# Graph layer with attention: five node pairs in a slot instead of four, with the starts and buffers that follow

**Profile.** The page is one execution under the profiler, slowest core; times in us unless marked ns, Lnnn a source line. Parts: engine busy times, 40 slices in busy tenths (PEclk is TensorE's granted clock), DMA queues, the critical chain, the costliest instruction groups (busy, mean ns, idle before and its releaser), DMA issues. The chain is left out here.

```text
span 1253.1 us, 26980 instructions
## 1 busy us (share of the span) xinstructions
PE 1206.2 (96%) x7635; PEld 1095.9 (87%) x7635; DVE 1071.6 (86%) x3333; ACT 739.0 (59%) x2165; POOL 855.5 (68%) x748
## 2 busy tenths in 40 slices
PE   7799999999999999999999999999999999999983
PEld 6588888888888988889999999999999899999872
DVE  4789888887878878799999999999999999999983
ACT  2544455556555555566666666666666566666661
POOL 1556656566656656656877878778787677878865
PEclk9899999999999999999999999999999999999996
DMA  5899988888888888853445444455454445444311
GB/s 200 271 300 325 313 276 286 275 268 277 278 274 283 266 280 272 275 170 104 119 117 140 124 124 136 132 145 142 123 144 144 134 115 155 146 127 136 115 60 47
DMA packets 113803, 238.61 MB, mean 190 GB/s; under 512 B 31669, under 2 KB 46201, under 8 KB 113656
## 3 DMA queue, kind: packets, MB, share of 16 engines
q1 hardware_dynamic: 85240, 167.55, 40.9%
q0 software_dynamic: 28416, 69.35, 19.5%
HBM read 156.07 MB, written 88.80 MB: 195 GB/s over the span
## 5 line engine op out<-in xcount | busy, mean ns | idle before, releaser
L549 POOL DMA_INDIRECT rows_in<-xrows_dram,slot x308 | 371.4, 1206 | 85.2 <-issue 81.4
L1145 PE MATMUL bank<-w_y,xT 128*128 128x256 f32 x1568 | 371.2, 382 | 16.9 <-DVEq L760 9.0
L1145 PEld LDWEIGHTS bank<-w_y,xT 128*128 128x128 f32 x1568 | 287.3, 191 | 51.5 <-DVEq L760 9.0
L1165 PE MATMUL bank<-w_kv,sd 128*128 128x512 f32 x1176 | 310.9, 400 | 0.0
L577 POOL DMA_INDIRECT out_dram<-area,where x196 | 218.3, 1114 | 60.5 <-issue 56.0
L643 ACT ACTIVATE square<-y 128x256 f32<-128x256 f32 x392 | 159.7, 409 | 168.7 <-DVE var L841 106.7
L1165 PEld LDWEIGHTS bank<-w_kv,sd 128*128 128x128 f32 x1176 | 211.4, 189 | 35.7
L653 ACT CAST sd<-bank 128x512 fp32r<-128x512 f32 x196 | 115.0, 587 | 158.4 <-PE bank L1157 158.4
L1165 PE MATMUL bank<-w_s,sd 128*128 128x256 f32 x1176 | 191.1, 298 | 0.4 <-DVE area L990 0.4
L833 DVE TENSOR_TENSOR y<-bank,bias_s 128x512 f32<-128x512 f32 x196 | 134.2, 685 | 61.9 <-PE bank L1145 61.9
L1165 PE MATMUL bank<-w_q,sd 128*128 128x264 f32 x1176 | 183.0, 291 | 0.0
(11 more groups left out here) (119 smaller groups left out, 1764.7 us busy)
## 6 DMA issues: line engine op xcount, KB each, us to landing
xT<-xt_dram SPq DMA_DIRECT2D x98, 512.0 KB, 4.6
out_dram<-y SPq DMA_DIRECT2D x98, 512.0 KB, 4.1
eT<-et_dram SPq DMA_DIRECT2D x98, 256.0 KB
dst_all<-dst_row_dram SPq DMA_DIRECT2D x49, 256.0 KB
ahead<-rows_in SPq DMA_DIRECT2D x42, 256.0 KB, 5.0
rows_in<-ahead SPq DMA_DIRECT2D x84, 128.0 KB, 2.6
rows_in<-xrows_dram,slot POOLq DMA_INDIRECT x392, 4.3
out_dram<-area,where POOLq DMA_INDIRECT x196
```

Of the source, the lines that this page charges most:

```text
L549: nc.gpsimd.indirect_dma_start(out=rows_in[:, t % RIN, i, :], out_offset=None, in_=xrows, in_offset=bass.IndirectOffsetOnAxis(ap=slot[:, t ...
L1145: ins = nc.tensor.matmul(node_bank(p)[:, i * D:(i + 1) * D], xT[:, u % RX, c, 2 * b + i, :], w_y[:, c, :], start=(c == 0), stop=(c == KC - 1))
L1165: ins = nc.tensor.matmul(to, rows[a][:, c * P:(c + 1) * P], weights[b][:, c, :], start=(first and n == 0), stop=(last and n == len(terms) ...
```

**Starting point.**

| | before |
|---|---|
| time, median of 3 (lowest to highest) | 1254.71 us (1254.36 to 1256.14) |
| profiled execution, its time | 1254.95 us |
| its span | 1253.1 us |
| TensorE matmul busy | 1206.2 us (96%) |
| VectorE busy | 1071.6 us (86%) |
| GpSimd busy | 855.5 us (68%) |
| ScalarE busy | 739.0 us (59%) |
| DMA moved | 238.61 MB, mean 190 GB/s |

**Reference program.**

```python
q = (x @ Wq + bq).reshape(n, H, C)
k = (x @ Wk + bk).reshape(n, H, C)
v = (x @ Wv + bv).reshape(n, H, C)
e = (edge_attr @ We).reshape(-1, H, C)
kj = k[src] + e
alpha = jnp.einsum('ehc,ehc->eh', q[dst], kj) / jnp.sqrt(jnp.float32(C))
ea = jnp.exp(alpha - segment_max(alpha, dst)[dst])
alpha = ea / (segment_sum(ea, dst)[dst] + 1e-16)
msg = (v[src] + e) * alpha[:, :, None]
out = segment_sum(msg, dst).reshape(n, H * C) + (x @ Ws + bs)
return layernorm(x + out)          # H = 8, C = 32, D = 256
```

**Patch.** Each slot holds five node pairs; the fifth stands behind the fourth on every engine (on VectorE behind `share_out` of the next slot). The scatters start at slot 38 instead of 48. `zout` holds 24 rows instead of 36, 36 tiles are gathered ahead instead of 42, still from tile 50 on and every third. The slots of the flag and mark work follow, and two scratch areas that shared the memory of `zout` are laid out anew.

```diff
-RZ = 36
+RZ = 24
-PER_SLOT = 4
+PER_SLOT = 5
-SCATTER_FROM = 48
-LATE = 11
+SCATTER_FROM = 38
-FLAGS_FROM = 8
-MARKS_FROM = 40
+FLAGS_FROM = 10
+MARKS_FROM = 50
-AHEAD, AHEAD_FROM, AHEAD_STEP = 42, 50, 3
+AHEAD, AHEAD_FROM, AHEAD_STEP = 36, 50, 3
...
-        late = flat[:, (RV + RMV + 2 * EG + LATE) * D:]
+        late = flat[:, (RV + RMV) * D:]
...
@@ gpsimd
-                p = pair_at(s - 1, 3)
-                if p is not None:
-                    node_pair(p)
+                for k in (3, 4):
+                    if pair_at(s - 1, k) is not None:
+                        node_pair(pair_at(s - 1, k))
                 gather(s + RIN)
                 for t in range(scattered_by(s - 1), scattered_by(s)):
                     scatter(t)
@@ scalar
-                for at_slot, k in ((s - 1, 3), (s, 0)):
+                for at_slot, k in ((s - 1, 3), (s - 1, 4), (s, 0)):
@@ vector
                 if den_g is not None:
                     share_out(den_g)
+                if pair_at(s - 1, 4) is not None:
+                    node_pair(pair_at(s - 1, 4))
                 messages(s - 7)
@@ tensor
                 pair(3)
+                pair(4)
```

More of the change, by code:

```diff
@@ L168, in build @@
         bias_kvq = flat[:, 0:3 * D]
-        early = flat[:, (RV + RMV + 2 * EG) * D:]
-        marks = early[:, 0:7 * TILES].rearrange("p (n t) -> p n t", t=TILES)
-        assert 7 * TILES <= LATE * D
+        marks = late[:, EDGE_GROUPS * P:EDGE_GROUPS * P + 7 * TILES].rearrange("p (n t) -> p n t", t=TILES)
+        assert EDGE_GROUPS * P + 7 * TILES <= (2 * EG + RZ) * D
         col_i, end_i, inner = marks[:, 0:2].bitcast(I32), marks[:, 2:4].bitcast(I32), marks[:, 4:7]
@@ L339, in extra @@
             if p >= FRONT:
-                n, m = 1 + (p - FRONT - FLAGS_FROM) // 4, (p - FRONT - MARKS_FROM) // 2
-                if p % 4 == 0 and 1 <= n < FLAG_STEPS:
+                n, m = 1 + (p - FRONT - FLAGS_FROM) // PER_SLOT, (p - FRONT - MARKS_FROM) // 2
+                if (p - FRONT) % PER_SLOT == 0 and 1 <= n < FLAG_STEPS:
                     return [("flags", n)]
@@ L350, in build @@
         assert (MARKS_FROM + 6) / PER_SLOT < LAG + 7
-        assert FLAGS_FROM == 2 * PER_SLOT and FLAG_STEPS < LAG + 7 + LATE
+        assert FLAGS_FROM == 2 * PER_SLOT and FLAG_STEPS < LAG
         block = ctx.enter_context(nc.Block())
```

**After the run.** The edit cost 0.9% of the run time.

The changed kernel took 1265.92 us (median, 1265.0 to 1270.03) against 1255.05 us before on the same chips: 1.009 times the time, 95% interval 1.0077 to 1.0104, about 11 us slower. One execution of a kernel of the experiments, the one with 36 rows in `zout`, took 6631 us; it is left out of that kernel's time and ratio.

What follows compares the result with a forecast made beforehand. TensorE was taken to bound both stretches, with moved node pairs summing to zero. 1254.7 us plus 2 us of TensorE waiting behind GpSimd plus 1.4 us from staged tiles ending sooner gave about 1258 us, range 1251 to 1264.

Steps and rivals of the forecast that it cites:

- the forecast loss: Whole kernel: 2 us of TensorE waiting plus 1.4 us from tiles staged ahead ending 18 slots sooner, on top of 1254.7.
- where the node pairs end: Slots 38 to 45: GpSimd has 5.23 us of work per 4.30 us, so TensorE waits an estimated 2 us.
- the late stretch: After the last tile staged ahead: 18 slots more at 4.38 us a slot, 0.08 us extra each, adding 1.4 us.
- TensorE bounds both stretches: Slots with node pairs and edge-only slots: TensorE is busy throughout, 11.2 us a slot with four pairs, 4.30 us edge-only.
- moving pairs sums to zero: Mixed stretch shrinks from 47 slots to 38, edge-only grows by nine; no pair is removed, so TensorE's sum is zero.
- the forecast lag: Slots 38 to 45: GpSimd falls 7.4 us behind, against about 5.4 us of slack in gathers issued three slots ahead.
- the forecast mechanism: From slot 38, early scatters on top of two gathers per tile overload GpSimd; TensorE waits an estimated 2 us.
- A scatter is priced at 1.40 us: GpSimd's work per slot: one scatter costs 1.105 us and 0.30 us idle behind it, 1.40 us together.
- The way to the faster side: Lag stays within slack; earlier scatters and lighter DMA traffic relieve GpSimd later, slots at 4.30 us, about 1251 us; chance 0.17.

**Why the prediction was wrong in size, and right in direction.**

The measured 1265.9 us lies above the range of 1251 to 1264; the forecast loss was 3.4 us and the measured one 10.9. The main cause of the outcome is that the change asks more of GpSimd and of the buffer `zout` where no node pairs run. 5.1 us are lost late, because GpSimd must gather every tile itself from tile 156 on instead of from tile 174, and about 4.5 us where the node pairs end, at least half of it because `zout` has 24 rows. Taking as many tiles ahead, 36, at a wider spacing, so that they last to tile 173, brought the kernel from 1265.9 to 1261.3 us; 36 rows in `zout` besides brought it to 1258.8 us, against 1254.4 before. The cause of the 4.4 us that are left is for the most part open.

The traces of the kernel before and of the changed one differ by 11.7 us. Of the 8.3 us that the forecast lacks, 3.7 are in the late stretch, 2.5 where the node pairs end, and 2.5 at the start and behind the last tile, which it put at nothing; 0.4 us go the other way.

- *TensorE bounds both stretches, and moving pairs sums to zero.* Held where the pipeline is full: a slot with five pairs lasted 12.97 us, one with four 11.24, which is one pair of 1.73 us. (The slots with pairs went from 46 to 37 on TensorE, not from 47 to 38; the difference of nine is right.) Tiles 8 to 36 took 356.8 us in the changed kernel and in every variant with one gather ahead in a slot. A remainder of 1.3 to 3.1 us stands at tile 36 in these five traces, and it arises before tile 8; 1.1 to 2.5 us lie behind the last tile. There is one trace of the kernel before to compare with, so it stays open how much of it is the change's and how much differs from run to run.
- *Where the node pairs end, GpSimd has 5.23 us of work per slot of 4.30 us for eight slots (38 to 45), falls 7.4 us behind and makes TensorE wait about 2 us for rows.* This step failed. The load was read rightly, the wait that comes first was not. A second deadline was left out: a tile's finished row needs the place in `zout` of the tile 24 before it, whose scatter is issued only a slot earlier. The scatter that ScalarE waited for longest released it 3.0 us after its issue. ScalarE waited 6.9 us for scatters, held up its copy of kv (the projected keys and values) and so TensorE; 4.5 us were lost, not 2, and none of it in a wait for gathered rows. With `zout` at 36 rows and all else as changed ScalarE's wait vanished and the loss fell by 3.3 us in the trace (by 2.4 in the pair of kernels with spaced tiles; TensorE's granted clock was at 1.2 GHz for 3.4 us behind this stretch of waits in the changed kernel alone, which the 3.3 holds and the 2.4 does not). Only then did the forecast lag appear: GpSimd fell 5.9 us further behind from slot 39 to slot 45, and TensorE waited once, 1.0 us. With 36 rows, scatters that start at slot 48 instead of 38 took off 1.1 us more, which is what the forecast mechanism was worth.
- *A scatter is priced at 1.40 us of GpSimd's time alone.* This belongs to the same step. The scatter that ScalarE waited for longest was busy for 1.01 us, and it freed its row 2.0 us after that. The Trainium skill, Perfetto Trace Analysis, section "DMA Instruction — SWDGE (GPSIMD)", says that the recorded end of a DMA issued from GpSimd is the end of writing its descriptors, not of moving the data. With that rule the trace agrees: the release comes 2.0 us behind the recorded end.
- *The late stretch, where GpSimd gathers every tile itself, lasts 18 slots longer at 4.38 us instead of 4.30: 1.4 us.* The mechanism was right, the size was wrong: it cost 5.1 us. The 4.38 came from a window at 1150 to 1200 us of the kernel before, where GpSimd was full but its gathers had not yet used up their lead, so that TensorE waited 0.7 us for rows in all. Once the lead is gone TensorE runs at GpSimd's pace, 4.54 us a tile, and the difference is 0.22 us, not 0.08. The kernel before reached that state only in its last slots. GpSimd's own work in such a slot, by the rows that the forecast used (two gathers 3.18, a scatter 1.40, a quarter of a small power instruction 0.30), is 4.88 us; the sum did not use it. Two runs show that GpSimd's load sets this stretch, which took 157.0 us: with 36 rows in `zout` and the scatters from slot 48, so that their backlog lasts to slot 175, it took 164.2 us, and with 42 tiles ahead 150.8 us.
- *The way to the faster side: a late stretch at 4.30 us, by lighter traffic and earlier scatters.* Did not happen; the 3 MB less did not make it faster, since the stretch is bound by GpSimd's instructions and not by the DMA engines (busy share 0.38 there).

The direction was forecast rightly, in the late stretch for the reason given, at the handover mostly for another one.

**What to carry to other kernels.**

When work is moved out of a stretch, list for every buffer that outlives the stretch how far its reuse lies behind the transfer that empties it, and compare that distance with issue plus landing; a ring of rows that had three slots to spare can end with one, as `zout` did here, while a scatter took 3.0 us from its issue to the release of its row. Take the price of a full engine from its own work per slot, not from the pace of a window in which a lead built up earlier is still being spent. Work gathered ahead should be spaced over the whole stretch that it relieves: 36 tiles, spaced to last to tile 173 instead of 155, took 4.6 us off the time (4.0 when each kernel is taken against the kernel before in its own rounds).

**What the runs showed that was not expected.**

An engine that is idle for almost half of the time can still be unable to take one more instruction in its order. GpSimd is busy for 82 of 150 us in the slots with node pairs of the changed kernel. With a second gather in every sixth of these slots its gathers ahead waited 103.7 us for a staging buffer, up to 10.2 at once, instead of 44.7 us, and the kernel was 27 us slower.

After the waits at the handover TensorE's granted clock was at its lower level, 1.2 GHz, for 3.4 us from 550.3 us on in the changed kernel. The window (busy us and instructions of PE, PEld, DVE, ACT and POOL, then granted clock, DMA share and GB/s):

```profile
550.00:554.00 4.00, 3.84 (x14) 3.42 (x15) 3.60 (x13) 2.27 (x6) 3.17 (x3) 0.57 0.68 206
```

The kernel with the same 24 rows and spaced tiles had no such stretch there and lost 5.8 us at the handover instead of 6.6; by this one pair of traces about 0.8 us of the 6.6 may be the clock's.
